# Maxima handed over in quarters at the start, with a shorter lead, and by GpSimd in place of SyncE

## The chip, the cores and the metric

The kernel runs on one core of one Trainium2 chip. The metric is the device time of one launch in microseconds (us). Three runs of the kernel before took 1063.41 us in the median (1057.99 to 1063.42). The profiled execution, from which all durations below come, took 1063.82 us, of which its trace spans 1062.0 us.

## The reference

One transformer layer over 16 batches of 512 tokens with 128 features, in fp32: layer norm, attention with 16 heads of 8 features, a residual sum, layer norm, a mixture of 8 experts of which each token uses 2, a residual sum.

```python
x = L0_attn_embeddings                                  # (16, 512, 128)
# attention on y = layernorm(x)
result = y @ w_qkv                                      # q, k, v: 16 heads of 8
scores = einsum('bnqd,bnkd->bnqk', q, k) / sqrt(128)
probs = softmax(scores, axis=-1)
x = x + einsum('bnqk,bnkd->bnqd', probs, v)
# experts on z = layernorm(x)
routed = top-2 of softmax(z @ gate_w.T), made to sum to 1
gate, up = split(einsum('th,ehq->teq', z, gate_up_proj))
x = x + sum_e routed[e] * ((silu(gate) * up) @ down_proj[e])
```

## The kernel before

**Two passes over the scores.** The softmax needs the maximum of each row of scores ahead of its exponentials. The kernel computes the scores twice. In the first pass (`score_for_max`, matmul in line 1107) the queries lie on the partitions: one operation computes 128 queries of two heads against 512 keys into `pair_ps`, and VectorE reduces it to two negated maxima per partition (`take_max`, line 730, "a maximum operation"). A batch has 32 of these. In the second pass (`score`, line 1120) the keys lie on the partitions and the exponential (ScalarE, line 1044) is written straight as the weights of the product with v (`weigh`, line 1132). There the maximum has to be subtracted inside the matmul: the rows of q have 48 entries (three-way bf16 splits) and 2 more, the "shift rows", which hold the negated maximum in two bf16 parts.

**The hand-over of maxima.** For half a batch (8 heads, 16 maximum operations): GpSimd splits the maxima into two bf16 parts `max_split` (lines 659 and 662); TensorE transposes them (line 1084) into a slot of `ring_ps`; ScalarE copies them to `maxT` (line 970); SyncE, in `load_shift`, writes `maxT` to DRAM (line 474), waits until it has landed, and loads it back as shift rows of `rows_all` by two DMAs (line 479). The first score of that half waits for `max_rows_in`.

**The order of work.** Time is counted in units: a batch has 16 units of four score matmuls with their four exponentials, one `weigh`, and two maximum operations. The table `ORDER` writes out what each of the 16 units of a period holds (`s0` to `s3` scores, `m0` and `m1` maximum operations, `w` the weighing, `q`, `k`, `v`, `x`, `maxT0`, `maxT1` the side work of later batches). The maximum operations run `LEAD` = 12 units ahead of the scores. So 24 of them stand ahead of the first score, in units -12 to -1. `maxT0` of the next batch stands in unit 13 and `maxT1` of the current batch in unit 4; the split stands one unit ahead of it on GpSimd, the hand-over one unit behind it on SyncE.

**What else each queue does in a period.** GpSimd: the layer norm of a later batch when unit 0 comes (lines 632, 634, 639, released by VectorE's line 705), the sum of context and x (line 586, unit 4), the bf16 split of q (lines 573 to 579, unit 7) and of k (the same lines, unit 12), and in units 51 to 58 of the whole run the splitting of the expert weights (lines 677 to 684). SyncE: writes of the q and k parts (line 450), loads of rows (line 469), loads of x. After unit 255 come the experts, whose setup is interleaved with the last 11 units and beyond. TensorE, ScalarE and VectorE walk one common list of jobs; GpSimd and SyncE have loops of their own over the units.

## Time and profile before

| | |
|---|---|
| median of 3 runs | 1063.41 us |
| profiled execution | 1063.82 us, span 1062.0 us |
| PE (TensorE) busy | 1012.0 us, 95% |
| DVE (VectorE) busy | 919.9 us, 87% |
| ACT (ScalarE) busy | 804.1 us, 76% |
| POOL (GpSimd) busy | 414.6 us, 39% |
| the chain that ended last | PE 77%, DVE 17% |

Busy time is the time in which an engine has an instruction in work; a DMA's issue counts for none of them. The windows view tells the stages apart: up to 52.8 us there is no score matmul (setup and the 24 leading maximum operations), then attention up to about 745 us, then the experts. The share that bounds a stage is read from its own windows.

### The profile page before, as it was taken

The page shows a single profiled execution, that of the slowest core. Times are in us where ns is not written, and L with a number is a line of the kernel's source. Part 1 is how long each engine was busy: PE and PEld are TensorE (multiplying, and loading weights), DVE is VectorE, ACT ScalarE, POOL GpSimd, SP SyncE. Part 2 cuts the span into 40 slices and gives each one's busy share as a digit, 9 for nine tenths or more (in the row PEclk, how much of TensorE's full clock was granted, in tenths as well). Part 3 has the DMA queues.
Part 4 walks back from the last instruction along what each step waited for, and adds up shares of the span by engine and source line. Part 5 has one row for each costly group of instructions (what it writes and reads, how often), then busy time and mean ns, then how long its engine had stood idle before and what let it go on. Part 6 is the DMA issues. An engine that isn't in the chain of part 4 may idle for free.

```text
span 1062.0 us, 18732 instructions
## 1 busy us (share of the span) xinstructions
PE 1012.0 (95%) x6056; PEld 446.0 (42%) x6056; DVE 919.9 (87%) x1436; ACT 804.1 (76%) x1553; POOL 414.6 (39%) x511
## 2 busy tenths in 40 slices
PE   3699999999999999999999999989899999999998
PEld 1123222222222222223222222223487788788786
DVE  3989999999999999999999998995588889877875
ACT  2078888888888888888888888777567766766654
POOL 5232232653223323323233331002266656655564
PEclk8589999999999999999999999999799999999999
DMA  5353562542534516335255252300431441343250
GB/s 134 79 100 78 126 127 62 108 86 62 111 81 92 111 40 129 84 65 113 61 111 93 51 106 74 55 13 2 160 137 45 179 170 45 146 170 115 77 179 20
DMA packets 72337, 100.84 MB, mean 95 GB/s; under 512 B 9712, under 2 KB 61680, under 8 KB 70192
## 3 DMA queue, kind: packets, MB, share of 16 engines
q1 hardware_dynamic: 71536, 98.93, 37.0%
q8 instruction: 48, 0.79, 0.3%
q10 hardware_dynamic: 704, 0.72, 0.2%
q14 instruction: 49, 0.40, 0.1%
HBM read 69.47 MB, written 30.15 MB: 94 GB/s over the span
## 4 chain that ended last, share of the span: by engine, by line
PE 77%; DVE 17%; issue 3%; ACT 1%; DMA 1%; SPq 0%; POOL 0%; ACTq 0%; DVEq 0%; POOLq 0%
PE pv_ps L1132 20%; PE ring_ps L1120 14%; DVE neg_max L730 13%; PE pair_ps L1107 9%; PE ring_ps L1139 4%; PE ring_ps L1141 4%; PE ring_ps L1140 4%; PE pair_ps L1092 3%; PE pv_ps L1212 3%; PE pv_ps L1214 3%; PE pv_ps L1213 3%; PE ring_ps L1069 2%; PE ring_ps L1072 2%; PE ring_ps L1076 2%; PE pair_ps L1139 1%
## 5 line engine op out<-in xcount | busy, mean ns | idle before, releaser
L730 DVE TENSOR_REDUCE neg_max<-pair_ps 128x2 f32<-128x1024 f32 x512 | 598.9, 1220 | 35.4 <-PE pair_ps L1107 32.7
L1044 ACT ACTIVATE probs<-ring_ps 128x512 f32<-128x512 f32 x1024 | 538.1, 603 | 92.5 <-PE ring_ps L1120 80.0
L1120 PE MATMUL ring_ps<-rows_all 50*128 50x512 bf16 x1024 | 281.0, 387 | 3.7 <-ACT probs L1044 1.5
L1132 PE MATMUL pv_ps<-probs,v_all 128*32 128x512 f32 x2048 | 277.4, 614 | 0.8 <-ACT ctxT L920 0.2
L1107 PE MATMUL pair_ps<-rows_all 48*128 48x512 bf16 x1024 | 231.2, 394 | 26.6 <-DVE neg_max L730 14.6
L1120 PEld LDWEIGHTS ring_ps<-rows_all 50*128 50x128 bf16 x1024 | 72.5, 94 | 271.1 <-ACT probs L1044 206.9
L601 POOL TENSOR_TENSOR gate_wgt<-gate_act,rows_all 128x512 f32<-128x512 f32 x88 | 113.5, 1292 | 107.0 <-ACT gate_act L999 106.9
L1107 PEld LDWEIGHTS pair_ps<-rows_all 48*128 48x128 bf16 x1024 | 52.2, 94 | 130.7 <-DVE neg_max L730 70.2
L659 POOL CAST max_split<-neg_max 128x32 bf16<-128x32 f32 x32 | 6.7, 209 | 254.5 <-DVE neg_max L730 254.5
L999 ACT ACTIVATE gate_act<-ring_ps 128x512 f32<-128x512 f32 x128 | 77.2, 603 | 12.4 <-PE ring_ps L1141 12.1
L1139 PE MATMUL ring_ps<-xnT_hi,w_gu_hi 128*128 128x512 f32 x192 | 80.7, 420 | 0.6 <-DVE hidden_lo L876 0.6
L1141 PE MATMUL ring_ps<-xnT_hi,w_gu_lo 128*128 128x512 f32 x192 | 75.9, 395 | 0.0
L1140 PE MATMUL ring_ps<-xnT_lo,w_gu_hi 128*128 128x512 f32 x192 | 75.8, 395 | 0.0
L1132 PEld LDWEIGHTS pv_ps<-probs,v_all 128*32 128x32 f32 x2048 | 40.9, 108 | 76.8 <-issue 70.4
L993 ACT CAST hidden_hi<-ring_ps 128x512 fp32r<-128x512 f32 x64 | 37.6, 588 | 46.7 <-DVE ring_ps L881 46.7
L993 ACT CAST hidden_hi<-pair_ps 128x512 fp32r<-128x512 f32 x64 | 37.7, 588 | 40.0 <-DVE pair_ps L881 40.0
L601 POOL TENSOR_TENSOR gate_wgt<-gate_act,v_all 128x512 f32<-128x512 f32 x40 | 51.6, 1292 | 35.5 <-ACT gate_act L999 35.5
L876 DVE TENSOR_TENSOR hidden_lo<-pair_ps,hidden_hi 128x512 fp32r<-128x512 f32 x64 | 44.1, 689 | 17.5 <-ACT hidden_hi L993 15.6
L876 DVE TENSOR_TENSOR hidden_lo<-ring_ps,hidden_hi 128x512 fp32r<-128x512 f32 x64 | 44.1, 689 | 13.5 <-ACT hidden_hi L993 11.9
L632 POOL TENSOR_SCALAR ln_var<-ln_mv 128x4 f32<-128x4 f32 x16 | 3.7, 233 | 123.6 <-DVE ln_mv L705 123.6
L1212 PE MATMUL pv_ps<-hidden_hi,w_down_hi 128*128 128x512 f32 x128 | 50.8, 397 | 1.1 <-DVE hidden_lo L876 1.0
L881 DVE TENSOR_TENSOR pair_ps<-pair_ps,gate_wgt 128x512 f32<-128x512 f32 x64 | 44.4, 694 | 7.4 <-PE pair_ps L1141 7.0
(125 smaller groups left out, 1281.6 us busy)
## 6 DMA issues: line engine op xcount, KB each, us to landing
rows_all<-route_scratch SPq DMA_DIRECT2D x11, 1536.0 KB, 10.9
q_scratch<-q_split SPq DMA_DIRECT2D x96, 128.0 KB, 2.4
rows_all<-q_scratch SPq DMA_DIRECT2D x62, 192.0 KB, 5.4
rows_all<-k_scratch SPq DMA_DIRECT2D x62, 192.0 KB, 6.0
k_scratch<-k_split SPq DMA_DIRECT2D x92, 128.0 KB, 2.4
v_all<-route_scratch SPq DMA_DIRECT2D x5, 1536.0 KB, 8.6
rows_all<-route_scratch SPq DMA_DIRECT2D x11, 512.0 KB, 7.5
xin<-n_L_attn_embeddings_dram SPq DMA_DIRECT2D x16, 256.0 KB, 8.0
```

What stands on the lines that cost most here:

```text
L601: nc.gpsimd.tensor_tensor(gate_wgt[:, m % 2], gate_act[:, m % 2], route_all[b % RRING][:, e], ALU.mult).then_inc(gate_wgt_done, 1)
L730: nc.vector.reduce_max(neg_max[:, half, :, pair, t], pair_of(("max", b, n)), AX.X, negate=True).then_inc(pair_taken, 1)
L876: nc.vector.tensor_tensor(hidden_lo[:, m % HRING], up_ps[m % 2], hidden_hi[:, m % HRING].bitcast(FP32), ALU.subtract).then_inc(hidden_lo_d ...
L999: nc.scalar.activation(gate_act[:, m % 2], gate_ps[m % 2], ACT.Silu).then_inc(gate_act_done, 1)
L1044: nc.scalar.activation(probs[:, g % 2, k % GH], slot(("score", b, k)), ACT.Exp, scale=SCALE).then_inc(probs_done, 1)
L1107: last = nc.tensor.matmul(pair_of(("max", b, n))[:, r], q_rows[b % 2][rows, half * HALF + pair, t * 128:(t + 1) * 128], k_rows[b % 2][rows ...
L1120: nc.tensor.matmul(slot(("score", b, GH * u + j)), k_rows[b % 2][rows, pair, t * 128:(t + 1) * 128], q_rows[b % 2][rows, pair, :], start=T ...
L1132: last = nc.tensor.matmul(pv_ps[32 * j:32 * j + 32, :], v_ext[b % 2][:, t, GH * grp + j], probs[:, u % 2, j], start=t == 0, stop=t == NT - 1)
L1139: nc.tensor.matmul(where, w_gu_hi[:, e, columns], x_hi, start=True, stop=False)
L1140: nc.tensor.matmul(where, w_gu_hi[:, e, columns], x_lo, start=False, stop=False)
L1141: return nc.tensor.matmul(where, w_gu_lo[:, e, columns], x_hi, start=False, stop=True)
L1212: nc.tensor.matmul(y_ps, w_down_hi[:, e], hidden_hi[:, m % HRING], start=e == 0, stop=False)
```

## The change

1. `LEAD` stays 12, but only 16 maximum operations (`AHEAD` = 8 units) stand ahead of unit 0. Units -4 to -1 have none. Units 2, 6, 10, 14, 22, 26, 30 and 38 get a third one (`MORE_AT`), so that from unit 39 on the lead is that of before.
2. Batches 0 to 2 hand their maxima over in quarters (8 maximum operations, 4 heads), at units that follow from where the quarter's last operation now stands: the split there, the transposition two units on, the hand-over in that same unit. Later batches have halves at the units of before.
3. `load_shift` moves from SyncE's loop to GpSimd's, and there stands ahead of the splits of maxima of the same unit and behind whatever earlier units hold. There are 12 quarters and 26 halves, so 38 hand-overs with 114 DMAs in place of 32 with 96.

```diff
-    LEAD = 12
+    LEAD, AHEAD = 12, 8
+    QUARTERED = 3
+    MORE_AT = (2, 6, 10, 14, 22, 26, 30, 38)
...
+    ops_at, n = {}, 0
+    for g in range(-LEAD, UNITS * B):
+        for i in range(2):
+            count = (1 if g < AHEAD - LEAD or g >= 0 else 0) + (1 if i == 1 and g in MORE_AT else 0)
+            ops_at[g, i] = range(n, min(n + count, OPS * B))
+            n = ops_at[g, i].stop
+    unit_of_op = {n: g for (g, i), ns in ops_at.items() for n in ns}
...
+    turn_unit = {(b, k): unit_of_op[OPS * b + OPS // 4 * (k + 1) - 1] + 2 for b in range(QUARTERED) for k in range(4)}
...
+                if name == "s1":
+                    for (b, k), when in turn_unit.items():
+                        if when == g:
+                            yield "outmaxT", b, k
+                            yield "maxT", b, k
+                if name[0] == "m" and name[1:].isdigit():
+                    for n in ops_at.get((g, int(name[1:])), ()):
+                        yield "max", n // OPS, n % OPS
...
+    split_unit = {(b, k): turn_unit[b, k] - 2 if b < QUARTERED else UNITS * b + unit_of(f"maxT{k}") - 1 for b, k in piece_at}
+    shift_unit = {(b, k): turn_unit[b, k] if b < QUARTERED else UNITS * b + unit_of(f"maxT{k}") + 1 for b, k in piece_at}
...
-                    for half in range(2):
-                        b = batch_at(g, T_SHIFT[half])
-                        if b is not None:
-                            load_shift(b, half)
...
+                def load_shift(b, k):
+
+                    n = piece_at[b, k]
+                    half, quarters = half_and_quarters(b, k)
+                    pairs = slice(half * HALF + quarters.start * HALF // 2, half * HALF + quarters.stop * HALF // 2)
+                    pool.wait_ge(maxT_done, n + 1)
+                    nc.gpsimd.dma_start(max_scratch[b % 2, half, quarters].rearrange("h j r (x c) -> (h j r x) c", c=128),
+                                 maxT[32 * quarters.start:32 * quarters.stop, half]).then_inc(max_written, 16)
+                    pool.wait_ge(max_written, 16 * (n + 1))
+                    pool.wait_ge(max_rows_in, 32 * n)
+                    for r in range(2):
+                        nc.gpsimd.dma_start(q_rows[b % 2][64 * r + STACK:64 * r + ROWS, pairs, :].rearrange("j (h p) s -> j h (p s)", p=2),
+                                     max_scratch[b % 2, half, quarters, :, r].rearrange("h j n -> j h n")
+                                     ).then_inc(max_rows_in, 16)
...
+                    for b, k in piece_at:
+                        if shift_unit[b, k] == g:
+                            load_shift(b, k)
+                    for b, k in piece_at:
+                        if split_unit[b, k] == g:
...
-                    if u % (UNITS // 2) == 0 and j == 0:
-                        pe.wait_ge(max_rows_in, 32 * (2 * b + u // (UNITS // 2) + 1))
+                    span = UNITS // pieces(b)
+                    if u % span == 0 and j == 0:
+                        pe.wait_ge(max_rows_in, 32 * (piece_at[b, u // span] + 1))
```

`piece_at` numbers the quarters and halves in order and `pieces(b)` is 4 or 2. `AHEAD`, `MORE_AT` and the order of GpSimd's loop have this effect on three places.

TensorE around the first score (line 1120 before, 1166 after; line 1107 or 1152 is a matmul of a maximum operation, 1072 or 1114 the projection of k, 1084 or 1128 the transposition of maxima). Before:

```order
L1107 MATMUL pair_ps<-rows_all 128x512
L1072 MATMUL ring_ps<-xnT,w_qk 128x512 [waits v_done]
L1107 MATMUL pair_ps<-rows_all 128x512 [waits pair_taken,rows_in1]
L1107 MATMUL pair_ps<-rows_all 128x512
L1107 MATMUL pair_ps<-rows_all 128x512 [waits pair_taken]
L1107 MATMUL pair_ps<-rows_all 128x512
L1084 MATMUL ring_ps<-ident_bf,max_split 64x128 [waits xnT_done,ident_done,max_split_done]
L1107 MATMUL pair_ps<-rows_all 128x512 [waits pair_taken]
```

After, with the first score at the end of the piece:

```order
L1152 MATMUL pair_ps<-rows_all 128x512 [waits pair_taken]
L1152 MATMUL pair_ps<-rows_all 128x512
L1114 MATMUL ring_ps<-xnT,w_qk 128x512 [waits xnT_done]
L1128 MATMUL ring_ps<-ident_bf,max_split 32x128 [waits q_taken,ident_done,max_split_done]
L1166 MATMUL ring_ps<-rows_all 128x512 [waits maxT_done,max_rows_in]
L1166 MATMUL ring_ps<-rows_all 128x512 [waits k_taken]
L1166 MATMUL ring_ps<-rows_all 128x512 [waits maxT_done]
```

Before, two more maximum operations stand ahead of the transposition and six behind it, ahead of the first score. Now the second quarter's transposition and the first score follow each other.

GpSimd from unit 12 of an ordinary period to the next unit 0 (lines 659 and 662, after 701 and 703: split of maxima; 573 to 579, after 594 to 600: split of k; 632, after 668: layer norm). Before:

```order
L659 CAST max_split<-neg_max 128x32 [waits maxT_ready,pair_taken]
L662 TENSOR_TENSOR max_split<-neg_max,max_split 128x32 [waits max_hi_done]
L573 CAST k_split<-qk_full 128x512 [waits k_written,k_taken]
L575 TENSOR_TENSOR qk_rest<-qk_full,k_split 128x512 [waits k_hi_done]
L577 CAST k_split<-qk_rest 128x512 [waits k_rest_done]
L579 TENSOR_TENSOR k_split<-qk_rest,k_split 128x512 [waits k_mid_done]
L632 TENSOR_SCALAR ln_var<-ln_mv 128x4 [waits mv_done]
```

After (ahead of batch 3):

```order
L701 CAST max_split<-neg_max 128x2x16 [waits maxT_ready,pair_taken]
L703 TENSOR_TENSOR max_split<-neg_max,max_split 128x2x16 [waits max_hi_done]
L594 CAST k_split<-qk_full 128x512 [waits k_written,k_taken]
L596 TENSOR_TENSOR qk_rest<-qk_full,k_split 128x512 [waits k_hi_done]
L598 CAST k_split<-qk_rest 128x512 [waits k_rest_done]
L600 TENSOR_TENSOR k_split<-qk_rest,k_split 128x512 [waits k_mid_done]
L608 DMA max_scratch<-maxT 64x128 [waits maxT_done]
L613 DMA rows_all<-max_scratch 2x2x1024 [waits max_rows_in,max_written]
L613 DMA rows_all<-max_scratch 2x2x1024
L668 TENSOR_SCALAR ln_var<-ln_mv 128x4 [waits mv_done]
```

The hand-over of the next batch's first half now stands behind the whole split of k.

GpSimd around unit 16, where the layer norm meets the quarters of batch 1. Before:

```order
L632 TENSOR_SCALAR ln_var<-ln_mv 128x4 [waits mv_done]
L634 TENSOR_TENSOR ln_rstd<-ln_var,minus_half 128x4 [waits var_done]
L639 TENSOR_SCALAR xn<-xin,ln_mv,ln_rstd 128x128 [waits xT_ready,rstd_done]
L639 TENSOR_SCALAR xn<-xin,ln_mv,ln_rstd 128x128 x3
L659 CAST max_split<-neg_max 128x32 [waits maxT_ready,pair_taken]
```

After:

```order
L668 TENSOR_SCALAR ln_var<-ln_mv 128x4 [waits mv_done]
L670 TENSOR_TENSOR ln_rstd<-ln_var,minus_half 128x4 [waits var_done]
L675 TENSOR_SCALAR xn<-xin,ln_mv,ln_rstd 128x128 [waits xT_ready,rstd_done]
L675 TENSOR_SCALAR xn<-xin,ln_mv,ln_rstd 128x128 x3
L608 DMA max_scratch<-maxT 32x128 [waits maxT_done]
L613 DMA rows_all<-max_scratch 2x1024 [waits max_rows_in,max_written]
L613 DMA rows_all<-max_scratch 2x1024
L701 CAST max_split<-neg_max 128x16 [waits maxT_ready,pair_taken]
L703 TENSOR_TENSOR max_split<-neg_max,max_split 128x16 [waits max_hi_done]
```

Between the layer norm and the next split of maxima (batch 1's third quarter, whose transposition stands in unit 19) there is now a whole hand-over, that of batch 1's second quarter, wanted in unit 20.

## Rows read from the trace of the kernel before

**Rows 1.** Page, busy time: microseconds (share of the span) x instructions.

```profile
PE 1012.0 (95%) x6056; PEld 446.0 (42%) x6056; DVE 919.9 (87%) x1436; ACT 804.1 (76%) x1553; POOL 414.6 (39%) x511
```

**Rows 2.** Windows: stretch, its length, each engine's busy us, PE clock, DMA share, GB/s.

```profile
20.00:40.00 20.00, 10.46 (x32) 2.52 (x32) 13.90 (x13) 1.76 (x3) 5.92 (x8) 0.50 0.61 131
62.00:165.00 103.00, 102.20 (x693) 29.15 (x692) 96.77 (x112) 90.46 (x179) 30.44 (x45) 1.00 0.47 100
270.40:313.40 43.00, 42.69 (x294) 12.34 (x291) 40.53 (x49) 37.72 (x74) 13.56 (x19) 1.00 0.42 89
```

**Rows 3.** Timeline, start to first score: start us, us, instructions, [idle before].

```profile
33.08 11.41 DVE L730 TENSOR_REDUCE neg_max<-pair_ps 128x2 f32<-128x1024 f32 x10 [0.99 <-PE pair_ps L1107]
33.18 0.61 POOL L573 CAST q_split<-qk_full 128x512 bf16<-128x512 f32 x1 [10.78 <-ACT qk_full L939]
35.78 1.15 POOL L579 TENSOR_TENSOR q_split<-qk_rest,q_split 128x512 bf16<-128x512 f32 x1
44.84 0.24 POOL L662 TENSOR_TENSOR max_split<-neg_max,max_split 128x32 bf16<-128x32 f32 x1
52.81 1.05 PE L1120 MATMUL ring_ps<-rows_all 50*128 50x512 bf16 x3
```

**Rows 4.** Groups of page part 5: the matmul and the reduction of a maximum operation.

```profile
L730 DVE TENSOR_REDUCE neg_max<-pair_ps 128x2 f32<-128x1024 f32 x512 | 598.9, 1220 | 35.4 <-PE pair_ps L1107 32.7
L1107 PE MATMUL pair_ps<-rows_all 48*128 48x512 bf16 x1024 | 231.2, 394 | 26.6 <-DVE neg_max L730 14.6
```

**Rows 5.** Timeline, GpSimd from unit 12 into the next period's unit 0.

```profile
304.78 0.21 POOL L659 CAST max_split<-neg_max 128x32 bf16<-128x32 f32 x1 [10.10 <-DVE neg_max L730]
307.87 1.16 POOL L579 TENSOR_TENSOR k_split<-qk_rest,k_split 128x512 bf16<-128x512 f32 x1
317.39 0.23 POOL L632 TENSOR_SCALAR ln_var<-ln_mv 128x4 f32<-128x4 f32 x1 [8.37 <-DVE ln_mv L705]
318.85 3.12 POOL L639 TENSOR_SCALAR xn<-xin,ln_mv,ln_rstd 128x128 f32<-128x128 f32 x4
```

**Rows 6.** Timeline, SyncE's queue and TensorE in the same stretch.

```profile
307.24 0.47 SPq L474 DMA_DIRECT2D max_scratch<-maxT  x1
308.97 0.53 SPq L479 DMA_DIRECT2D rows_all<-max_scratch  x2
309.60 3.75 SPq L450 DMA_DIRECT2D k_scratch<-k_split  x6
313.39 0.59 PE L1120 MATMUL ring_ps<-rows_all 50*128 50x512 bf16 x3
```

**Rows 7.** Source line 474 and window 300 to 316: time to landing.

```profile
DMA to landing us min/median/max: 1.7/1.7/3.6
rows_all<-q_scratch SPq DMA_DIRECT2D x1, 192.0 KB, 3.3
```

**Rows 8.** Timeline, the hand-over of a second half and unit 8.

```profile
283.94 1.27 POOL L586 TENSOR_TENSOR x_all<-x_all,ctx_out 128x512 f32<-128x512 f32 x1
284.78 0.47 SPq L474 DMA_DIRECT2D max_scratch<-maxT  x1
291.91 0.39 PE L1120 MATMUL ring_ps<-rows_all 50*128 50x512 bf16 x2
```

**Rows 9.** Timeline, GpSimd and TensorE in units 53 to 61 (expert weights).

```profile
202.85 0.45 POOL L684 TENSOR_TENSOR w_down_lo<-w_raw,w_down_hi 128x128 fp32r<-128x128 f32 x1
205.98 0.39 PE L1120 MATMUL ring_ps<-rows_all 50*128 50x512 bf16 x2
217.33 0.45 POOL L684 TENSOR_TENSOR w_down_lo<-w_raw,w_down_hi 128x128 fp32r<-128x128 f32 x1
218.84 0.21 POOL L659 CAST max_split<-neg_max 128x32 bf16<-128x32 f32 x1 [1.06 <-DVE neg_max L730]
219.98 0.24 PE L1084 MATMUL ring_ps<-ident_bf,max_split 128*64 128x128 bf16 x1
```

More of the change, by code:

```diff
@@ L105, in jobs @@
                         yield name[:4], b, grp
+                elif "maxT" in name and period + BATCH_OF[name[-5:]] < QUARTERED:
+                    continue
                 elif name in BATCH_OF or name[:3] == "out":
@@ L121, in attention_moe_kernel @@
     T_ROWS = (T_PUT_K, -UNITS)
-    T_SHIFT = tuple(unit_of(f"maxT{half}") + 1 for half in range(2))
     T_LOAD_X1, T_X1 = 1, UNITS + 4
@@ L966, in take_side @@
                     if kind == "maxT":
-                        act.wait_ge(maxT_ready, 2 * b + k + 1)
+                        half, quarters = half_and_quarters(b, k)
+                        rows = slice(32 * quarters.start, 32 * quarters.stop)
+                        act.wait_ge(maxT_ready, piece_at[b, k] + 1)
                         if b > 0:
-                            act.wait_ge(max_written, 16 * (2 * b + k - 1))
-                        nc.scalar.copy(maxT[:, k], where[0:64, 0:64].bitcast(BF16)).then_inc(maxT_done, 1)
+                            act.wait_ge(max_written, 16 * (earlier_piece(b, k) + 1))
+                        nc.scalar.copy(maxT[rows, half], where[rows, 0:64].bitcast(BF16)).then_inc(maxT_done, 1)
                 act.wait_ge(weights_in, 32)
@@ L1079, in fill_side @@
                     if kind == "maxT":
-                        pe.wait_ge(max_split_done, 2 * b + k + 1)
+                        half, quarters = half_and_quarters(b, k)
+                        rows = slice(32 * quarters.start, 32 * quarters.stop)
+                        pe.wait_ge(max_split_done, piece_at[b, k] + 1)
                         if b == 0:
@@ L1083, in fill_side @@
                         wait_slot(pe, (kind, b, k))
-                        nc.tensor.transpose(where[0:64, 0:64].bitcast(BF16), max_split[:, k].rearrange("q j n -> q (j n)"),
+                        nc.tensor.transpose(where[rows, 0:64].bitcast(BF16),
+                                            max_split[:, half, quarters].rearrange("q h j n -> q (h j n)"),
                                             ident_bf[:]).then_inc(maxT_ready, 1)
```

49 lines of the change are left out of this document (23 added, 26 removed).

## The prediction

> **What bounds the kernel now.** I read the busy shares first: TensorE 95% over the span, VectorE 87% [rows 1]. A mean over stages with different limits says little, so the windows come next. In 20 to 40 us TensorE is half busy at a granted clock of 0.50, and VectorE works through the maximum operations. From 62 us the clock is 1.00; TensorE is busy 102.20 of 103 us and VectorE 96.77 [rows 2]. One whole period of 16 units, 270.4 to 313.4, holds 42.69 us of TensorE in 43.0 and 40.53 of VectorE. So a unit lasts 43.0 / 16 = 2.69 us, TensorE sets it, and VectorE is 2.5 us per period behind. The reader is to see two things: whatever makes TensorE wait in attention comes on top in full, and VectorE can't take much more. The timelines then show who must be ready when TensorE arrives. GpSimd is the queue to follow, as every hand-over now stands in it.
>
> **Start.** The first 16 maximum operations end at 33.08 + 11.41 = 44.49 us [rows 3]. The 8 after them, with the split and the transposition between, put the first score at 52.81. After the change only the second quarter's split (up to 45.08 as in the row of 44.84) and one transposition stand between: about 45.5. The first quarter's shift rows must have landed too. Its eighth reduction ends at 33.08 + 2 x 1.14 = 35.4, its split at 35.9; then GpSimd has the split of q, which took 33.18 to 36.93, 3.75 us. So the hand-over begins at 39.7.
>
> **Price of a hand-over from GpSimd.** No row shows a DMA that GpSimd issues. SyncE's takes 1.73 us from the write (307.24) to the loads (308.97), and 0.53 for both issues [rows 6]; the landing of the loads has no row, the write's is 1.7 in the minimum and 3.6 in the maximum, a 192 KB load's 3.3 [rows 7]. Lower end, all as from SyncE: 1.73 + 0.27 (second issue begins) + 1.7 = 3.7 us until the rows are in, and 2.3 us of GpSimd. Upper end: a write at its maximum, one ordinary GpSimd instruction (1.16, rows 5) per issue, a load at 3.3: 3.6 + 1.2 + 3.3 = 8.1, and 3.6 + 2.3 = 5.9 of GpSimd. Since the k writes, which SyncE issued behind the loads (309.60, rows 6), now run beside the hand-over, I take 2.4 + 1.0 + 2.3 = 5.7, and 2.4 + 2.0 = 4.4 of GpSimd; this is near the middle. The Trainium skill (DMA: Bandwidth & Descriptors, Anatomy of one DMA — SWDGE (gpsimd) path) fits 2.0 us plus bytes / 436e3 to a DMA from GpSimd, nearly all of it completion. By that an estimate of the price is some 4.4 us, the boundaries below would cost nearly nothing, and the sum would be about +8 instead of +25. No run has shown yet whether that holds here.
>
> With 5.7 the first quarter's rows are in at 45.4, just in time. The start gives back 52.81 - 45.6 = 7.2 us (5 at the upper price).
>
> **Catching up.** Eight maximum operations move from the start into units 2 to 38. VectorE: 8 x 1.22 = 9.8 us [rows 4]; it was idle 103 - 96.8 = 6.2 us in that stretch, so 3.6 remain. TensorE: 16 matmuls of 231.2 / 1024 = 0.23 us, 3.6 us. They run at the same time, so 4 us. Ends: 2.8 (TensorE's 0.8 idle filled), 9.8 (VectorE in full).
>
> **Unit 16, batch 1.** GpSimd's layer norm begins with VectorE's statistics, 317.39 where unit 0 began at 313.39, and ends at 318.85 + 3.12 = 321.97 [rows 5, 6]: 8.6 us into the unit-0 stretch. Until now nothing urgent followed. Now the second quarter's hand-over follows (4.4 us on GpSimd) and then the third quarter's split (0.55): 13.5 us. TensorE comes to its transposition in unit 19, after 3 x 2.69 + 0.5 = 8.6. It waits 4.9 us (2.8 to 6.4). That wait also covers the rows wanted in unit 20.
>
> **Unit 32, batch 2.** The third quarter's split stands behind the layer norm itself: 8.6 + 0.5 = 9.1 us, and TensorE wants it in unit 34, at 2 x 2.69 + 0.5 = 5.9. Wait 3.2 us, whatever a DMA costs. The other quarters have two units or more to spare by the same arithmetic.
>
> **Expert weights.** In unit 53 the hand-over waits behind two experts' splitting and starts at 202.85 + 0.45 = 203.3 [rows 9]. Its rows land at 209.0; TensorE wants them at 205.98 (unit 56): 3.0 us (1.0 to 5.4). The later experts' splitting is pushed by 4.4 us, from 217.78 to 222.2; the next split of maxima then ends at 222.7, and TensorE, already 3.0 late, asks at 219.98 + 3.0. So this is covered, 3 us in all.
>
> **Boundaries of batches 3 to 15.** This term decides. The split of maxima ends at 305.3, then GpSimd splits k until 307.87 + 1.16 = 309.03 [rows 5]. SyncE wrote at 307.24, 1.8 us earlier [rows 6]. From 309.03 with 5.7 us the rows are in at 314.7; the first score of the next batch stood at 313.39, without a wait. TensorE waits 1.3 us, and VectorE and ScalarE run dry behind it. 13 times: 17 us. At 3.7 us nothing is lost (0), at 8.1 it is 3.7 each (48). A gain is excluded: no wait for these rows exists to be removed.
>
> **Second halves.** GpSimd is free at 283.94 + 1.27 = 285.2, 0.4 us behind SyncE's 284.78; rows in at 290.9, wanted at 291.91 [rows 8]. Nothing; at 8.1 it is 1.4 each, 12 times, 17.
>
> **What leaves SyncE.** Its 96 DMAs of maxima go; q and k writes no longer wait for the shift loads. No step of TensorE waits for those writes, since a batch's first maximum operation comes some 6 units behind its loads. Worth nothing. The experts' stage has the same order and starts when attention ends.
>
> **Sum.** -7.2 + 4 + 4.9 + 3.2 + 3.0 + 17 = +25 us on 1063.8 us: 1089. The profiled execution is 0.4 us from the median of the runs, so I don't correct. Lower ends: -7.2 + 2.8 + 2.8 + 3.2 + 1.0 = +2.6, 1066. Upper ends: -5 + 9.8 + 6.4 + 3.2 + 5.4 + 48 + 17 = +85, 1149; all together they are unlikely.
>
> **Rivals.**
> First, the early start is what is left. Place: boundaries and the layer norm. If a hand-over takes under 4.4 us (313.39 - 309.03), all boundaries are free; if the waits in units 19 and 34 moreover give VectorE the time to catch up, the terms overlap and the sum is -7.2 + 2.8 + 1.0 = -3.4, about 1060: not slower. For it: SyncE's own price is 3.7. Against it: TensorE and VectorE go through the same job list with two buffers between, so a wait of TensorE stops VectorE after two reductions, and the 3.2 us of unit 34 hang on no DMA.
>
> Second, hand-overs as cheap as SyncE's, with the queue's waits as worked out: +3 to +8, 1067 to 1072. The boundaries are free, units 19, 34 and 56 are not. For it: the payload is 16 KB and 8 KB, and the sum by the page's price.
>
> Third, VectorE holds up GpSimd's DMAs. VectorE is busy 94% of a period, in reductions of 1.22 us [rows 2, 4]. If each of three DMAs waits for half a reduction more, 0.6 us, the price is 7.5 and a boundary costs 3.1 us: 13 x 3.1 = 40, units 19 and 56 some 3 more: +52, 1116. Against it: GpSimd's ordinary instructions keep their durations beside these reductions, 1.16 us for every fp32 subtraction. The Trainium skill (SBUF — State Buffer, SBUF: two separate sides) names such a lock, and says that it falls when VectorE runs a two-port mode; the reductions here read PSUM, so by its wording it would stay away.
>
> That the change does not do what it says isn't open: the printed orders show the first score behind 16 operations and the DMAs on GpSimd.
>
> **Chances.** My forecast (price 4.7 to 7, 1078 to 1105) 0.45; second rival 0.25; third and everything above 1105 0.15; first rival 0.15. Half a per cent, 5.3 us, is what a measurement of this kernel can tell from no change. The first rival lies across that line: 0.06 faster, 0.09 the same; of the second some 0.06 fall within it. So faster 0.07, same 0.15, slower 0.78. The range leaves out the first rival's most and the tail above: 1063 to 1120.
>
> **What the new profile would show.** First score near 45.6 us, not 52.8. TensorE idle at transpositions of maxima ahead of units 19 and 34, released by GpSimd's split. At every boundary, a gap of TensorE ahead of a batch's first score, released by a load of rows from the maxima's scratch, and a period of 44.3 instead of 43.0 us. GpSimd's queue: write to loads 2.4 us, the write never before k's split has ended. I am wrong if the period stays at 43.0 us (price under 4.4), if it grows while these gaps are absent, or if the layer norm comes earlier than 8.6 us into its period.

## The result, and the profile after

The changed kernel took 1131.6 us in the median of 4 runs (1128.3 to 1142.4) against 1062.7 us in the median of 4. The ratio, taken over all these runs and not from the medians, is 1.0675 with the interval 1.0606 to 1.0744. It is slower, as forecast, but by 69 us and not by 25, and outside the range. The profiled execution took 1129.12 us, with a span of 1127.3.

From the page of the kernel after: busy times, TensorE's clock by slice (tenths of full speed), and two of the costliest groups (busy us, mean ns | idle before).

```profile
PE 1032.4 (92%) x6062; PEld 450.1 (40%) x6062; DVE 922.5 (82%) x1436; ACT 808.4 (72%) x1559; POOL 480.4 (43%) x637
PEclk8599999888999999989999999999999999999999
L1166 PE MATMUL ring_ps<-rows_all 50*128 50x512 bf16 x1024 | 289.5, 395 | 37.4 <-DMA rows_all<-max_scratch 32.8
L613 POOL DMA_DIRECT2D rows_all<-max_scratch x76 | 42.0, 555 | 79.9 <-DMA max_scratch<-maxT 79.9
```

Beside [rows 1], TensorE has 20 us more of busy time for almost the same matmuls: part of them ran at half the clock, as the dips in the PEclk row say. The score's matmul idles 32.8 us for shift rows, a group that had no such wait before. GpSimd itself stands still for 79.9 us between its 38 writes and their loads. Its busy time is 65.8 us more, and nearly all of that is the issuing of its 114 DMAs (42.0 us for the loads and 23.4 for the writes). So for GpSimd the profile does count a DMA's issue as busy, other than the section on the time before says of every engine.

Windows of the kernel after, columns as in [rows 2]: three periods of 16 units, each from one layer norm's `ln_var` to the next.

```profile
99.70:156.00 56.30, 48.12 (x308) 13.44 (x308) 44.06 (x52) 39.21 (x78) 22.18 (x38) 0.91 0.37 86
208.00:263.40 55.40, 48.24 (x291) 13.79 (x291) 40.84 (x48) 38.07 (x75) 31.07 (x60) 0.87 0.34 68
309.70:356.10 46.40, 42.90 (x283) 11.62 (x280) 40.74 (x48) 37.03 (x74) 17.02 (x26) 0.97 0.44 87
```

Against the 43.0 us of [rows 2], the 13 periods are 45.8, 56.3, 52.0, 55.4, 46.4, 46.3, 45.2, 43.8, 46.6, 48.2, 47.5, 47.7 and 47.6: 628.8 us in all where the same count over the kernel before gives 560.8 (45.0, then 43.0 or 43.2). So 68.0 us are lost inside attention. The first `ln_var` stands 3.6 us earlier than before (53.91 for 57.52), and 68.0 - 3.6 = 64.4 is the difference of the two profiled executions (65.3) but for 0.9. In 1-us windows over this stretch, the time lost to the lower clock (its length times one minus the granted clock) sums to 28.4 us (1.8 before), and TensorE's idle time to 49.7 (4.6 before). The increases are 26.6 and 45.1 us, 71.7 together; where the clock is low within a wait the time is in both, so they needn't sum to 68 exactly.

Now the places that the forecast named. First the start, in the timeline of the kernel after.

```profile
39.47 0.76 POOL L608 DMA_DIRECT2D max_scratch<-maxT  x1
42.25 1.07 POOL L613 DMA_DIRECT2D rows_all<-max_scratch  x2 [2.02 <-DMA max_scratch<-maxT]
45.16 1.14 PE L1166 MATMUL ring_ps<-rows_all 50*128 50x512 bf16 x3
```

The first score stands at 45.16, where [rows 3] have 52.81. At the first `ln_var` about half of that lead is left; it stands in GpSimd's queue behind the second quarter's loads, and TensorE and VectorE have extra operations in between. Next one of the milder boundaries, to be read beside [rows 5, 6].

```profile
298.91 1.16 POOL L600 TENSOR_TENSOR k_split<-qk_rest,k_split 128x512 bf16<-128x512 f32 x1
300.01 0.60 POOL L608 DMA_DIRECT2D max_scratch<-maxT  x1
302.36 1.12 POOL L613 DMA_DIRECT2D rows_all<-max_scratch  x2 [1.75 <-DMA max_scratch<-maxT]
306.29 0.60 PE L1166 MATMUL ring_ps<-rows_all 50*128 50x512 bf16 x3 [1.70 <-DMA rows_all<-max_scratch]
```

The write begins where k's split ends, the loads 2.35 us behind it, and the rows are in 6.2 us behind the write; TensorE waited 1.70. The worst boundary shows SyncE's traffic between the same steps.

```profile
247.40 3.75 SPq L486 DMA_DIRECT2D k_scratch<-k_split  x6
250.41 0.59 POOL L608 DMA_DIRECT2D max_scratch<-maxT  x1
254.31 0.33 SPq L505 DMA_DIRECT2D rows_all<-q_scratch  x1
254.39 1.12 POOL L613 DMA_DIRECT2D rows_all<-max_scratch  x2 [3.39 <-DMA max_scratch<-maxT]
259.27 1.03 PE L1166 MATMUL ring_ps<-rows_all 50*128 50x512 bf16 x3 [4.27 <-DMA rows_all<-max_scratch]
```

Before, SyncE issued the write, the loads and only then the six k writes (309.60 in [rows 6]). Now the k writes are on their way ahead of GpSimd's write, and the row loads (192 KB each) start beside its loads. The rows were in 8.8 us behind the write.

Neither of the two is typical. Over the 13 boundaries of batches 3 to 15 the time from the write to the rows' landing is 7.5 us in the median. It goes with the time at which the row loads start. At eight boundaries they start with GpSimd's loads, as at 482.92 below, and the hand-over takes 7.4 to 8.8 us. At 300.01 they start 0.9 us later than GpSimd's loads, with the 6.2 us above. At three boundaries they start 1.0 to 1.6 us later, as at 396.87, and the hand-over takes 5.3 to 5.6, though the k writes run beside the write there too. At the last one (763.79) SyncE has nothing under way, and it takes 4.6. The last line of each piece is the time to landing of the two loads of that boundary.

```profile
482.87 1.12 POOL L613 DMA_DIRECT2D rows_all<-max_scratch  x2 [2.18 <-DMA max_scratch<-maxT]
482.92 0.33 SPq L505 DMA_DIRECT2D rows_all<-q_scratch  x1
DMA to landing us min/median/max: 3.6/3.9/4.2
395.26 1.12 POOL L613 DMA_DIRECT2D rows_all<-max_scratch  x2 [2.22 <-DMA max_scratch<-maxT]
396.87 0.34 SPq L505 DMA_DIRECT2D rows_all<-q_scratch  x1
DMA to landing us min/median/max: 1.9/1.9/2.0
```

And the clock falls at such a wait; windows of the kernel after behind the waits ending at 259.27 (4.27 us), 306.29 (1.70) and 352.49 (3.18):

```profile
260.00:262.00 2.00, 2.00 (x11) 0.20 (x8) 1.24 (x2) 1.48 (x3) 0.00 (x0) 0.50 1.04 166
308.00:312.00 4.00, 4.00 (x34) 2.04 (x30) 3.65 (x11) 3.67 (x8) 2.07 (x3) 1.00 1.03 169
352.00:356.00 4.00, 3.51 (x16) 0.75 (x17) 2.38 (x9) 2.22 (x5) 0.00 (x0) 0.63 1.04 157
```

The clock is the third number from the end. A mean of 0.50 is the lower level, 1.2 GHz, throughout; 0.63 is a mixture of the two; behind the wait of 1.70 us it stays at 1.00. The window 260 to 262 has TensorE busy for 2.00 of 2.00 us and so looks healthy; its matmul count must be read beside it: 11 in 2 us, where 308 to 312 has 34 in 4 us.

### The profile page after: what moved, and what is told of

Read it like the earlier page. It is cut to its first block, busy times and chain, and to the rows that moved or that the text cites. A ratio compares the mean times of both kernels' runs of the same rounds, so it can differ in the third digit from the quotient of the medians.

```text
span 1127.3 us, 18806 instructions
## 1 busy us (share of the span) xinstructions
PE 1032.4 (92%) x6062; PEld 450.1 (40%) x6062; DVE 922.5 (82%) x1436; ACT 808.4 (72%) x1559; POOL 480.4 (43%) x637
## 4 chain that ended last, share of the span: by engine, by line
PE 69%; DVE 11%; DMA 8%; POOL 6%; issue 5%; ACT 2%; SPq 0%; ACTq 0%; POOLq 0%; DVEq 0%
PE pv_ps L1178 17%; PE ring_ps L1166 13%; DVE neg_max L770 8%; PE pair_ps L1152 7%; DMA rows_all<-max_scratch 4%; PE ring_ps L1185 4%; PE ring_ps L1187 4%; PE ring_ps L1186 4%; DMA max_scratch<-maxT 3%; PE pv_ps L1258 2%; PE pair_ps L1137 2%; PE pv_ps L1260 2%; PE pv_ps L1259 2%; PE ring_ps L1118 2%; PE ring_ps L1111 1%
## 5 line engine op out<-in xcount | busy, mean ns | idle before, releaser
L1166 PE MATMUL ring_ps<-rows_all 50*128 50x512 bf16 x1024 | 289.5, 395 | 37.4 <-DMA rows_all<-max_scratch 32.8
L1178 PE MATMUL pv_ps<-probs,v_all 128*32 128x512 f32 x2048 | 284.4, 628 | 0.8 <-ACT ctxT L960 0.2
L1152 PE MATMUL pair_ps<-rows_all 48*128 48x512 bf16 x1024 | 235.1, 396 | 25.8 <-DVE neg_max L770 14.4
L701 POOL CAST max_split<-neg_max 128x32 bf16<-128x32 f32 (+1 forms) x38 | 7.8, 205 | 262.3 <-DVE neg_max L770 262.3
L1152 PEld LDWEIGHTS pair_ps<-rows_all 48*128 48x128 bf16 x1024 | 53.7, 94 | 122.1 <-DVE neg_max L770 65.3
L613 POOL DMA_DIRECT2D rows_all<-max_scratch x76 | 42.0, 555 | 79.9 <-DMA max_scratch<-maxT 79.9
L916 DVE TENSOR_TENSOR hidden_lo<-ring_ps,hidden_hi 128x512 fp32r<-128x512 f32 x64 | 44.1, 688 | 13.5 <-ACT hidden_hi L1035 11.9
L921 DVE TENSOR_TENSOR ring_ps<-ring_ps,gate_wgt 128x512 f32<-128x512 f32 x64 | 44.5, 695 | 7.7 <-PE ring_ps L1187 5.2
```

The lines of the kernel that those rows point to most:

```text
L916: nc.vector.tensor_tensor(hidden_lo[:, m % HRING], up_ps[m % 2], hidden_hi[:, m % HRING].bitcast(FP32), ALU.subtract).then_inc(hidden_lo_d ...
L1152: last = nc.tensor.matmul(pair_of(("max", b, n))[:, r], q_rows[b % 2][rows, half * HALF + pair, t * 128:(t + 1) * 128], k_rows[b % 2][rows ...
L1166: nc.tensor.matmul(slot(("score", b, GH * u + j)), k_rows[b % 2][rows, pair, t * 128:(t + 1) * 128], q_rows[b % 2][rows, pair, :], start=T ...
L1178: last = nc.tensor.matmul(pv_ps[32 * j:32 * j + 32, :], v_ext[b % 2][:, t, GH * grp + j], probs[:, u % 2, j], start=t == 0, stop=t == NT - 1)
```

## The experiments

Each ratio is against the kernel before on the same chip. Two experiments may stand on different chips, so a difference of a few us between them is rough.

**gp_only: the kernel before, the hand-overs alone moved to GpSimd.** No quarters, no earlier start.

```diff
-                def load_shift(b, half):        # in SyncE's program
-                    sp.wait_ge(maxT_done, 2 * b + half + 1)
-                    sp.dma_start(max_scratch[...], maxT[:, half]).then_inc(max_written, 16)
+                def load_shift(b, half):        # in GpSimd's program
+                    pool.wait_ge(maxT_done, 2 * b + half + 1)
+                    nc.gpsimd.dma_start(max_scratch[...], maxT[:, half]).then_inc(max_written, 16)
```

> The kernel before with one part of the change: the hand-over of halves is issued by GpSimd, nothing else moves (lead 12, no quarters). Theory A (the place in GpSimd's queue): in ordinary periods the changed kernel has the same queue, so the boundaries of batches lose what they lose there: its 9 ordinary periods from batch 4 on lasted 46.6 us in the mean, 3.6 more than 43.0. 15 boundaries at 3.6 and some 10 for the expert weights: about +60, 1115 to 1130. Rival (the quarters and the reordered start carry the loss): the ordinary boundaries cost little by themselves, 1063 to 1080.

Measured: 1120.7 us, ratio 1.0581 (1.0519 to 1.0642). From its timeline at a boundary, and its list of waits (sum, times, longest):

```profile
294.61 0.58 POOL L569 DMA_DIRECT2D max_scratch<-maxT  x1
297.47 1.05 POOL L574 DMA_DIRECT2D rows_all<-max_scratch  x2 [2.28 <-DMA max_scratch<-maxT]
302.71 0.61 PE L1120 MATMUL ring_ps<-rows_all 50*128 50x512 bf16 x3 [3.52 <-DMA rows_all<-max_scratch]
PE ring_ps L1120 <- DMA rows_all<-max_scratch: 43.6, 16, 4.5
```

A hand-over of 8.1 us, a wait of 3.52, and 30.7 us lost to the clock in 12 stretches behind the first batch's start. This profiled execution was the longest of its four runs (1131.2). The change of queue alone costs 60 us, as the first expectation had it.

**quarters_sp: the kernel after, with the hand-overs issued by SyncE again.** Quarters and the earlier start stay.

```diff
-                    nc.gpsimd.dma_start(max_scratch[b % 2, half, quarters]...)
+                    sp.dma_start(max_scratch[b % 2, half, quarters]...)
```

> The changed kernel with its hand-overs issued by SyncE again, at the units of the change; quarters, shorter lead and order as changed. Theory A: the start's gain of 7.6 us stays, the catching up costs some 4, no boundary waits, and at unit 32 the split behind the layer norm still costs 3: 1058 to 1063, the same as before. Rival (the order is at fault): 1085 or more, with the long periods of batches 1 to 3.

Measured: 1071.4 us, 1.0104 (1.0086 to 1.0122). Windows, its first two periods and one later:

```profile
49.70:99.60 49.90, 46.24 (x301) 12.23 (x301) 44.71 (x50) 38.93 (x76) 13.11 (x23) 0.98 0.50 105
99.60:147.60 48.00, 45.79 (x308) 13.13 (x307) 44.03 (x52) 38.91 (x77) 14.25 (x24) 1.00 0.38 88
196.40:239.40 43.00, 42.69 (x294) 12.34 (x292) 40.54 (x49) 37.75 (x75) 27.62 (x54) 1.00 0.39 88
```

It starts 7.85 us earlier, but its first three periods are 49.9, 48.0 and 48.8: 15.7 us over the same three before. From the fourth on it runs as before. So the start brings less than quarters and extra operations cost. The time lies between the two expectations: no gain, but no 1085 either. This half costs 11 us and gp_only's 60; together they make the result.

**filled: the kernel after, with 12 matmuls whose result nobody uses ahead of TensorE's wait at each batch's first score**, so that the clock stays up.

```diff
                         if u == 0 and b > 0:
+                            wait_slot(pe, ("score", b, GH * u + j))
+                            fill(slot(("score", b, GH * u + j)), b, 12)
                         pe.wait_ge(max_rows_in, 32 * (piece_at[b, u // span] + 1))
```

> The changed kernel with 12 matmuls of 48x512 more, without use, into the slot of a batch's first score, ahead of its wait for the shift rows (batches 1 to 15). At full clock they take 12 x 0.22 = 2.6 us and lie in the wait where there is one. Theory B (a wait of TensorE brings the granted clock down to the lower of its levels for some microseconds behind it, and that is about half of the loss): the stretches at low clock behind the boundaries go, some 2 us each in 10 periods, and the time falls by 10 to 20 us, to about 1115. Rival (the clock is no part of it; TensorE waits out the time either way): the same, or up to 15 us more where the fillers outlast the wait: 1131 to 1146.

Measured: 1138.0 us, 1.0752 (1.0714 to 1.0789). In its profiled execution the low clock costs 17.1 us, not 28.4, and TensorE idles 21.9 us, not 49.7; its waits for rows are shorter:

```profile
PE ring_ps L1175 <- DMA rows_all<-max_scratch: 9.5, 9, 1.9
```

The time is no better, inside the range of the expectation that gave the clock no part: 15 fillers of 2.6 us are 39 us of TensorE, which is what the idle and the clock gave back. In total the experiment is inconclusive; it shows only that the clock's loss is smaller with work in the wait. Nor did fillers always keep the clock up: it fell with waits of 0.46, 0.79 and 0.61 us left behind them (at 392.29, 440.26 and 631.23).

**calm: the kernel after, with SyncE holding its k writes until the shift rows of the same unit are in.**

```diff
+                        for piece, n in piece_at.items():
+                            if shift_unit[piece] == g:
+                                sp.wait_ge(max_rows_in, 32 * (n + 1))
                         put(k_split, k_scratch, ...)
```

> The changed kernel, where SyncE holds its k writes until the shift rows of the same unit have landed, as it did before because both stood in its queue. Theory C (the GpSimd DMAs are slow because the k writes and row loads run beside them): write to loads at the boundaries falls from 2.8 us towards the 2.1 of the undisturbed second halves, loads land in 1.7 to 2.0 instead of 2.6, a boundary gains 1 to 1.5 us and with the clock 15 to 30 us in all: 1100 to 1117. Rival (the lateness behind the split of k decides, neighbours on the DMA engines hardly count): within 5 us of the changed kernel.

Measured: 1101.7 us, 1.0381 (1.0332 to 1.0430).

```profile
PE ring_ps L1169 <- DMA rows_all<-max_scratch: 6.1, 10, 1.8
```

A wait more on SyncE makes the kernel 30 us faster. Waits for rows fall from 32.8 us to 6.1, the clock's loss from 28.4 to 11.9, the write's landing (median) from 2.4 us to 1.9. GpSimd's instructions are the same: the traffic beside them made the difference. Two things have to be said with it. What is held is more than the k writes, since the row loads stand behind them in SyncE's queue. At 11 of the 13 boundaries the hand-over now takes 4.5 to 4.8 us. And the traffic has only moved: it now meets the second halves, GpSimd stands 98.9 us in all for the landing of its writes (79.9 before this edit), and TensorE waits 5.6 us more in seven places for rows of k that come late.

**gp_k_behind: gp_only, with k's split two units later in GpSimd's order**, so that the hand-over stands ahead of it.

```diff
-                    b = batch_at(g, T_K)
+                    b = batch_at(g, T_K + 2)
```

> The kernel before with the halves' hand-over on GpSimd (as gp_only), and GpSimd's split of k two units later, behind the hand-over of unit 14. Theory A+C (the place behind k's split, and the k writes beside the hand-over because of it): GpSimd is at its write when maxT is there, no k part exists yet to be written beside it, write to loads 2.1, second issue 0.55, landing 2.0, so 4.7 us from 307 to 311.7, ahead of 313.4: no wait at the boundaries, periods of 43.0, except units 48 to 64 with the expert weights (some 8 more): 1065 to 1078. Rival (DMAs from GpSimd are too slow wherever they stand): waits of 1 us or more stay at most boundaries, 1100 or more.

Measured: 1068.5 us, 1.0075 (1.0051 to 1.0099). Timeline at a boundary, and the waits:

```profile
310.73 0.58 POOL L569 DMA_DIRECT2D max_scratch<-maxT  x1 [2.19 <-ACT maxT L970]
312.75 1.05 POOL L574 DMA_DIRECT2D rows_all<-max_scratch  x2 [1.44 <-DMA max_scratch<-maxT]
313.80 0.62 POOL L558 CAST k_split<-qk_full 128x512 bf16<-128x512 f32 x1
314.51 3.74 SPq L450 DMA_DIRECT2D k_scratch<-k_split  x6
PE ring_ps L1120 <- DMA rows_all<-max_scratch: 2.3, 3, 1.5
```

Write to loads 2.02 us instead of 2.9, no traffic of k beside it, and 52 of gp_only's 60 us are gone, as the first expectation had it. The issue from GpSimd costs little; its place, and the traffic that it meets there, cost nearly all.

**gp_only_calm: gp_only, with SyncE holding the k writes until the hand-over has landed.** It leaves GpSimd's order as it is and takes the traffic away.

```diff
+                        if batch_at(g, T_SHIFT[0]) is not None:
+                            sp.wait_ge(max_rows_in, 32 * (2 * batch_at(g, T_SHIFT[0]) + 1))
                         put(k_split, k_scratch, ...)
```

> gp_only (halves handed over by GpSimd behind k's split, lead 12), where SyncE holds its k writes of unit 14 until that hand-over has landed. It parts the two causes that the k split two units later took away together. Theory C in the strong form (the traffic beside the hand-over makes it late; the place costs only 1.8 us of a margin of 2): write to loads 2.1, 0.55, landing 1.9, so 4.6 us from 309.0 to 313.6, waits of 0.2 us, no low clock: 1070 to 1080 (the expert weights' 8 us stay). Rival (the place behind k's split is enough for waits of 1 us and more, with the clock behind them): 1090 to 1105.

Measured: 1082.0 us, 1.0187 (1.0166 to 1.0209).

```profile
PE ring_ps L1122 <- DMA rows_all<-max_scratch: 9.8, 9, 2.5
```

It lies 2 us above the range of the first expectation. This splits gp_only's 60 us: 39 go with SyncE's traffic beside the hand-over, k writes and the row loads behind them, and with the low clock that the long waits brought; 13 more go when k's split stands behind (gp_k_behind); 8 remain. The 13 aren't the place alone, as holding the writes brings waits of its own: the rows of k are late at six places (3.2 us in all).

**late3: the kernel before, hand-overs on SyncE, made late by three small DMAs (1.3 us each) that are waited for** ahead of the first half's hand-over. No queue changes; only lateness is added.

```diff
+                    for trip in range(TRIPS if half == 0 and b > 0 else 0):
+                        sp.dma_start(idle_scratch[trip % 2], maxT[0:32, 0]).then_inc(idle_in, 16)
+                        sp.wait_ge(idle_in, 16 * (TRIPS * (b - 1) + trip + 1))
                     sp.dma_start(max_scratch[...], maxT[:, half])
```

> The kernel before, all on SyncE, where the hand-over of the first half of batches 1 to 15 begins with three small DMAs to a scratch that nobody reads, each waited for (3 x 1.7 = 5.1 us, against a margin of some 2 us). No GpSimd DMA, no quarters. Theory B (lateness by itself brings waits of some 3 us and behind each a stretch at the lower clock): periods of 43 + 3.1 + 1.7 to 3.4 us, low-clock stretches behind most boundaries, 1063 + 15 x 5.5 = about 1145. Rival (the clock fell for another reason of the changed kernel, GpSimd's or the DMA engines' load): periods of 46.1 and a clock of 1.00, about 1109.

Measured: 1110.3 us, 1.0492 (1.0444 to 1.0539). That is the number of the rival, which kept the clock at 1.00, but by luck: the clock did fall, and the waits are shorter than expected (2.1 us in the mean and not 3.1). One boundary, with the 4 us ahead of the clock's fall and the 4 us of it, and the waits:

```profile
238.11 0.60 PE L1126 MATMUL ring_ps<-rows_all 50*128 50x512 bf16 x3 [1.73 <-DMA rows_all<-max_scratch]
236.00:240.00 4.00, 2.27 (x19) 0.45 (x15) 2.77 (x3) 1.56 (x4) 0.00 (x0) 0.96 0.34 87
240.00:244.00 4.00, 4.00 (x27) 2.33 (x24) 2.15 (x10) 2.30 (x6) 2.27 (x4) 0.62 0.53 132
PE ring_ps L1126 <- DMA rows_all<-max_scratch: 31.2, 15, 4.3
```

Lateness alone brings the low clock, without GpSimd, but at fewer of the boundaries: 13.6 us lost in the 13 periods. How often it comes with a wait of which length shows when the waits of after, gp_only and late3 in attention are laid beside the granted clock of 2-us windows around each (from 2.5 us before its end to 12 us behind it). These are the waits for shift rows or for a split of maxima; gp_only's first, with the clock still low from the start, is left out. At 11 of the 30 falls the clock was down before the wait ended; the last column counts only the time behind it:

```
TensorE's wait       waits   clock fell   lost behind the wait
over 2.5 us            23        23         1.7 to 3.4 us
1.3 to 2.5 us          15         7         1.7 to 3.4 us
under 1.3 us            7         0         -
```

The last row doesn't make short waits safe. In the kernel before the clock falls at 678.9, behind two waits of 0.83 and 0.79 us for VectorE (676.71 and 678.11), and filled has the three falls named above.

**norm_behind: the kernel after, with a unit's hand-over and splits ahead of the layer norm of that unit in GpSimd's order.** This was to test the working for unit 16.

```diff
+                    for b, k in piece_at:           # now ahead of the layer norm's instructions
+                        if shift_unit[b, k] == g:
+                            load_shift(b, k)
```

> The changed kernel with GpSimd's hand-overs and splits of maxima of a unit ahead of its layer norm of the same unit. Theory (the layer norm's 8.6 us make the waits of units 19 and 34 and the clock's fall behind them): the waits of 6.65 and 2.9 us at the transpositions go and the periods of batches 1 and 2 lose their 5.1 and 1.7 us of low clock in part: 12 to 16 us less, 1115 to 1120. Rival (the write of the second quarter beside row loads, 5.7 us in that place, is what is late, and the extra maximum operations fill the periods anyway): 5 us or less.

Measured: 1130.9 us, 1.0669 (1.0639 to 1.0699): no gain. Its timeline at units 16 to 19:

```profile
96.88 0.54 POOL L608 DMA_DIRECT2D max_scratch<-maxT  x1 [4.53 <-ACT maxT L1012]
104.58 1.03 POOL L613 DMA_DIRECT2D rows_all<-max_scratch  x2 [7.17 <-DMA max_scratch<-maxT]
107.13 3.13 POOL L690 TENSOR_SCALAR xn<-xin,ln_mv,ln_rstd 128x128 f32<-128x128 f32 x4
110.22 0.19 POOL L677 CAST max_split<-neg_max 128x16 bf16<-128x16 f32 x1
110.77 0.29 PE L1128 MATMUL ring_ps<-ident_bf,max_split 128*32 128x128 bf16 x1 [6.44 <-POOL max_split L679]
```

The write now stands 7.4 us earlier, and GpSimd waits 7.17 us for its landing, which falls among SyncE's bulk loads. TensorE waits 6.44 where it waited 6.65. But the layer norm is not out of the way. The split that TensorE waits for belongs to the next unit, and the norm (105.63 to 110.26) now stands between the loads and that split. In both orders the norm, the landing and the loads are all ahead of it, so this experiment can't tell them apart, and it doesn't refute that the norm is part of the wait. An estimate from these rows: without the norm the split would have ended near 106.1, and TensorE, there at 104.33, would have waited 1.8 us. quarters_sp has the norm ahead of the same split (at 104.08) and no hand-over between, and no wait there. So it takes both.

**Three versions with SyncE's hand-overs, for the cost of the quarters.** quarters_lead12 has quarters in batches 0 to 2 and no earlier start:

```diff
-    LEAD = 12
+    LEAD, AHEAD = 12, 12
+    QUARTERED = 3
+    MORE_AT = ()
```

> Quarters for batches 0 to 2 on SyncE, lead 12 as before and no extra maximum operations. The order of quarters alone. Theory D (the extra operations are what quarters_sp loses): no cost, 1060 to 1063, but for the wait for a split behind the layer norm at unit 32's neighbourhood, 0 to 4. Rival (the quarters' own transpositions and copies cost 1 to 2 us a batch, as the periods of 45 to 46 us in the run with quarters up to batch 13 suggest): 1065 to 1070.

Measured: 1068.8 us, 1.0071 (1.0047 to 1.0095); periods 47.5, 45.4, 44.6, then 43.0: 6.6 us, some 2 us for each batch in quarters, though no maximum operation is moved into them. Part of this can be placed: TensorE idles 3.5 us more in these three periods than in the same of the kernel before. Of its waits 2.2 us are scores that wait for ScalarE's copy of v, and 0.7 are transpositions of maxima that wait for ScalarE too, each for a slot of `ring_ps`. The low clock at the start costs 1.1 us more. extras8 starts early and spreads the eight extra operations wider, with quarters in four batches and GpSimd's splits of maxima ahead of its layer norm:

```diff
-    QUARTERED = 3
-    MORE_AT = (2, 6, 10, 14, 22, 26, 30, 38)
+    QUARTERED = 4
+    MORE_AT = (2, 10, 18, 26, 34, 42, 50, 58)
```

> quarters_sp with its eight extra maximum operations 8 units apart (2, 10, ... 58) in place of 4, quarters in batches 0 to 3, and GpSimd's splits of maxima ahead of its layer norm. Theory D (VectorE takes an extra operation up in its slack if 8 units lie between): each costs some 0.6 us, and no wait at unit 34: 1057 to 1062. Rival (1.22 us each wherever they stand): 1063 to 1069. If the order of units at a lead under 12 costs by itself, 1070 and more.

Measured: 1067.1 us, 1.0052 (1.0034 to 1.0070); periods 48.2, 46.6, 47.9, 43.4, then 43.0. Better than quarters_sp by 4 us, with three things changed at once, and still not ahead of the kernel before. spread, ordered like extras8, puts one extra operation at units 6, 35, 64 and so on to 209, and quarters to batch 13:

```diff
-    QUARTERED = 3
-    MORE_AT = (2, 6, 10, 14, 22, 26, 30, 38)
+    QUARTERED = 14
+    MORE_AT = (6, 35, 64, 93, 122, 151, 180, 209)
```

> Quarters and the shorter lead with SyncE's hand-over, the eight extra maximum operations in units 6, 35, 64 ... 209 (29 apart) in place of 2 to 38, quarters up to batch 13, GpSimd's splits of maxima ahead of its layer norm. Theory D (an extra operation costs VectorE's whole 1.22 us when the next comes 4 units later, since two buffers let no backlog build up; far apart, VectorE's 0.15 us of slack per unit takes it up and TensorE pays only its 0.45 us): 8 x 0.45 = 3.6 us, and the start's 7.8 stay: 1057 to 1061, faster than before by a few us. Rival (each costs its 1.22 us wherever it stands, 9.8 in all): 1063 to 1067; or quarters bring waits of their own: more.

Measured: 1105.5 us, 1.0431 (1.0399 to 1.0463): a clear miss. Eleven of 13 periods are 44 to 48 us at a clock near 1.00; the second and third, of 51.8 and 54.9, hold two waits for rows, 11.3 us in all. A price of the quarters in each batch that has them fits this, but it isn't shown apart from the rest. No version ran faster than the kernel before.

## Why the prediction failed, step by step

**Start, -7.2: right.** The first score came at 45.16 (forecast near 45.6), 7.65 us earlier than before.

**Price of a hand-over, 5.7: too low, 7.5 at the boundaries in the median.** Write to loads was forecast at 2.4; at the 12 boundaries with a wait it was 2.35 to 2.86, but for 3.98 once. The next term, 1.0, was high: both issues were begun within 0.6. The last term failed: 2.3 for the landing, where the second load took 4.2 to 4.5 at the eight boundaries with row loads beside it and 2.0 to 2.3 at the three where these come late. The Trainium skill's fit (DMA: Bandwidth & Descriptors, Anatomy of one DMA — SWDGE (gpsimd) path), 2.0 us plus bytes / 436e3, which fed the second rival, agrees within 0.4 us with undisturbed stretches: landings of 1.6 to 2.0 us. Beside SyncE's traffic the trace differs (median 2.4 for the 16 KB write and up to 3.7, and up to 5.4 for the 8 KB write of a quarter), and the measurement decides. The step that failed here was to count only the k writes as running "beside the hand-over". The row loads behind them in SyncE's queue do too, and they cost the more. In calm and gp_only_calm this traffic is worth 30 and 39 us.

**Boundaries, 13 x 1.3 = 17: the term that was mis-sized, and with it a step left out.** Waits stood at 12 of the 13 boundaries, 30.2 us together (0.80 to 4.27), and the ordinary periods from batch 4 on are 46.6 us in the mean, 3.6 more instead of 1.3. The mechanism and the place were right: gp_k_behind takes the hand-over out from behind k's split, and the waits go from 43.6 us to 2.3. The time that TensorE leaves was right too: it comes to the first score 4.6 us behind the write (forecast 4.4), so a hand-over of 7.5 us makes it wait 2.9. Two things make the size. The traffic lengthens the waits. And with each wait over 2.5 us TensorE fell to 1.2 GHz, which costs another 1.7 to 3.4 us. **The forecast had no term for the clock at all**, though [rows 2] show 0.50 at the start, where TensorE was half busy, and 1.00 where it was hardly idle. That omission is the largest error: some 27 us. The Trainium skill (TensorE: Matmul & The Clock Gate, HAM oscillation — how this bites in real kernels) tells of a kernel whose matmuls wait on DMAs and which so loses part of its time to the half clock; the table under late3 agrees: 30 of 45 waits there came with a fall to the lower level.

**Catching up, +4: too low.** In quarters_sp, the three batches with quarters lose 15.7 us: 2.85 are unit 34's wait and 1.7 the clock behind it, 6.6 the quarters by themselves (quarters_lead12), and the rest, near 5, is left for the extra operations. So by subtraction the extra operations were about right, and the price of smaller pieces had no term. Half of it is TensorE waiting for ScalarE (quarters_lead12); the rest stays open but for 1.1 us of the clock.

**Unit 16, +4.9: right place and order, one term too low.** In the timeline of the kernel after:

```profile
101.20 3.12 POOL L675 TENSOR_SCALAR xn<-xin,ln_mv,ln_rstd 128x128 f32<-128x128 f32 x4
103.47 1.32 SPq L572 DMA_DIRECT2D w_raw<-in_L_ffn_down_proj_dram  x1
104.28 0.64 POOL L608 DMA_DIRECT2D max_scratch<-maxT  x1
110.00 1.05 POOL L613 DMA_DIRECT2D rows_all<-max_scratch  x2 [5.08 <-DMA max_scratch<-maxT]
111.62 0.29 PE L1128 MATMUL ring_ps<-ident_bf,max_split 128*32 128x128 bf16 x1 [6.65 <-POOL max_split L703]
```

The layer norm ends at 104.3, the write follows, and the split stands behind the loads, as worked out. But the loads stand 5.7 us behind the write, not 2.4. From 98.05 to 104.79 SyncE had issued two loads of x and eight of the experts' raw weights; they landed by 109.53, and this write of 8 KB at 109.71. The last row load had landed at 105.30. The forecast had none of this traffic. The wait was 6.65, and the clock was low within it and until 117.5. norm_behind could not show what the norm alone is worth, as said there.

**Unit 32, +3.2: right.** 2.87 us at 161.11, released by GpSimd's split; the clock added 1.7.

**Expert weights, +3.0: right as a wait, wrong as a period.** Unit 56 waited 2.62 us, but the period is 55.4, 12.4 over: that wait and the 4.27 of the next boundary, and the low clock at both (6.8 us, of which 1.3 lie within the waits).

**Second halves, 0: right. SyncE's relief, 0: wrong.** But for unit 56, no wait stands ahead of the unit 8 of a batch in halves. What left SyncE let its k writes and the row loads behind them go earlier, straight into the hand-overs. That was called worth nothing. It is worth a loss, of the order of the 30 us that calm gives back.

**The rivals.** The first and second fell with the measured price. The third, VectorE holding up GpSimd's DMAs, came near the measured size: its price of 7.5 and its wait of 3.1 us at a boundary are what the trace has, and by luck, as its reason was wrong. In the timeline of the kernel after, a second half's hand-over in a stretch free of SyncE's bulk:

```profile
317.91 8.28 DVE L770 TENSOR_REDUCE neg_max<-pair_ps 128x2 f32<-128x1024 f32 x7
320.91 0.68 POOL L608 DMA_DIRECT2D max_scratch<-maxT  x1
323.02 1.14 POOL L613 DMA_DIRECT2D rows_all<-max_scratch  x2 [1.43 <-DMA max_scratch<-maxT]
```

Seven reductions run back to back, and write to loads is 2.11 us, as short as for any 16 KB write in this trace. The reductions don't hold it up, which agrees with the wording of the Trainium skill (SBUF — State Buffer, SBUF: two separate sides) that the prediction leaned on.

**The range.** Its upper end of 1120 left the upper ends of the terms, 1149, as unlikely. They weren't independent: one cause, the traffic, stood behind the boundaries and unit 16, and one effect, the clock, came with nearly every long wait.

## What to carry to other kernels

A hand-over is priced by what runs beside it and by what stands ahead of it in its queue, more than by its own issue: here place and traffic made 52 of 60 us. Moving k's split by two units took these back, and one more wait on the other queue 39 of them. Look for all that the other queue holds there, not only for its next transfer. When a change frees a queue, ask which transfers start earlier and whom they meet. Where TensorE sets the time, give each new wait a second price: here every wait for maxima over 2.5 us cost another 1.7 us or more at the lower clock.

## What was not expected of the hardware

- A DMA issued by GpSimd kept its queue 0.60 us for a write and 0.56 for each load; SyncE's 0.25 to 0.5 [rows 6].
- The landing of GpSimd's 16 KB write ranged from 1.7 us to 6.7 (both in gp_only_calm), and of its 8 KB write from 1.6 to 8.4 (both in calm), with nothing changed in the write. The long ones shown above stood beside SyncE's bulk transfers.
- Each fall of the clock at a wait cost 1.7 or 3.4 us, and once 5.1, part of it at times within the wait itself; a wait of 3.5 us could so cost near 7 in all (302.71 in gp_only).
- Open: the part of the quarters' 2 us a batch that is neither in TensorE's waits nor in the clock, and what decides, among waits of 1.3 to 2.5 us, which ones the clock follows.
